# Two attention layers and routed experts: second expert matrix as the loaded operand, second attention with a semaphore for each load

## The edit

In `experts` the second product has its operands exchanged: blocks of the second matrix are loaded, the hidden values stream, and channels stand on the partitions of the result. ScalarE takes the result out with the bias added per partition (three bias tiles), the tensor engine turns it back in four blocks of 128 rows through one buffer, and VectorE scales each by the gate. In `window` the two setup blocks are gone: their work stands in the main block, each load with a semaphore of its own; batches are 8, 8, 8, 4 and 4 tiles; the list of tiles per expert is made at the end of `window`. In `attention` one widening of a table comes later.

```diff
 # attention, VectorE
-                dve.wait_ge(second_in, 32)
-                widen(ext_second, tab_second, 1.0, second_set)
                 for x in range(WW):
                     turn_keys(0, x)
+                    if x == WW // 2:
+                        dve.wait_ge(second_in, 32)
+                        widen(ext_second, tab_second, 1.0, second_set)
...
 # window
-    BT = N // P
-    NBAT = NTT // BT
+    SIZES = [8, 8, 8, 4, 4]
...
+                sp.dma_start(srow[:], ssum.rearrange("h (a f) -> (h a) f", a=P // HEADS)).then_inc(rec_in, 16)
+                sp.dma_start(wp0[:], w_proj0.rearrange("(t p) n -> p t n", p=P)).then_inc(w0_in, 16)
...
+                sp.wait_ge(rec_set, 1)
+                sp.dma_start(srec.rearrange("h (a f) -> (h a) f", a=P // HEADS), srow[:]).then_inc(rec_out, 16)
+                sp.wait_ge(rec_out, 16)
                 for t in range(OS):
                     load_tile(t)
+                sp.dma_start(wv[:], qkv_w[:, 2 * C:3 * C].rearrange("(t p) n -> p t n", p=P)).then_inc(wv_in, 16)
...
-                    t = i - G_AT - BT
-                    if 0 <= t < NTT:
+                    for t in scatters.get(i, ()):
                         scatter(t)
...
-                for t in range(STEPS - G_AT - BT, NTT):
+                for t in range(START[NBAT - 1], NTT):
                     scatter(t)
...
+                list_tiles()
...
 # experts, SyncE
-                for j in range(SRING):
-                    load_weights(j)
+                load_weights(0)
                 load_tile(0)
+                for j in range(1, SRING):
+                    load_weights(j)
...
 # experts, tensor engine
-                    for t in range(TT):
-                        if q == 0 and i >= 1:
-                            pe.wait_ge(summed, TT * (i - 1) + t + 1)
+                    for c in range(CT):
+                        if q == 0 and i >= 1:
+                            pe.wait_ge(drained, CT * (i - 1) + c + 1)
                         for n, (a, b) in enumerate(PASSES):
-                            mm = pe.matmul(pd[:, t, 0:C], hr[:, a, j % RING, t * P:(t + 1) * P],
-                                           wr[:, b, j % WRING, CT:2 * CT, :],
+                            mm = pe.matmul(pd[:, c, :], wr[:, b, j % WRING, CT + c, :], hr[:, a, j % RING, :],
                                            start=(q == 0 and n == 0), stop=(q == HT - 1 and n == 2))
+                def turn_out(i, t):
+                    pe.wait_ge(drained, CT * (i + 1))
+                    pe.wait_ge(summed, TT * i + t)
+                    for c in range(CT):
+                        mm = pe.matmul(py[:, c * P:(c + 1) * P], yt[:, c, t * P:(t + 1) * P], ident[:], start=True, stop=True,
+                                       is_transpose=True)
+                    mm.then_inc(y_turned, 1)
...
                     if j >= LAG:
                         second(j - LAG)
...
+                    if j >= HT and j < NJ and LAG <= j % HT < LAG + TT:
+                        turn_out(j // HT - 1, j % HT - LAG)
...
 # experts, ScalarE
+                def drain(i):
+                    act.wait_ge(down, HT * (i + 1))
+                    if i >= 1:
+                        act.wait_ge(y_turned, TT * i)
+                    for c in range(CT):
+                        act.activation(yt[:, c], pd[:, c], ACT.Identity, bias=b2e[:, i % 3, c:c + 1]).then_inc(drained, 1)
...
+                    if i >= 1 and q == LAG - 1:
+                        drain(i - 1)
 # experts, VectorE
+                def out_rows(i, t):
+                    dve.wait_ge(y_turned, TT * i + t + 1)
+                    if t == 0 and i >= 2:
+                        dve.wait_ge(added, 16 * TT * (i - 1))
+                    dve.tensor_scalar(yo[:, i % 2, t], py[:, 0:C], gt[:, i % 3, t:t + 1], None, ALU.mult).then_inc(summed, 1)
...
                     if j + AHEAD < NJ:
                         split_w(j + AHEAD)
+                    if i >= 1 and LAG < q <= LAG + TT:
+                        out_rows(i - 1, q - LAG - 1)
```

More of the change, by code:

```diff
@@ L910, in window @@
     P_AT, L_AT, G_AT = S_AT + 2, S_AT + 3, S_AT + 4
-    BT = N // P
-    NBAT = NTT // BT
+    IMG = N // P
+    SIZES = [8, 8, 8, 4, 4]
+    NBAT, BT = len(SIZES), max(SIZES)
+    START = [sum(SIZES[:k]) for k in range(NBAT)]
+    TILES = ROUTED_TILES
+    tile_e, tile_b, own = plan
     OS, XS, VS, RS = 3, 13, 8, 12
@@ L967, in window @@
         idx = s.sb("idx", [P, NTT, 2], U32)
+        count_i = s.sb("count_i", [P, 32], I32)
+        count = s.sb("count", [P, 32])
+        counts = s.sb("counts", [P, EXPERTS])
+        steps = s.sb("steps", [P, 8])
+        te = s.sb("te", [P, EXPERTS + 1])
+        cx = s.sb("cx", [P, EXPERTS + 1])
+        over = s.sb("over", [P, EXPERTS, 8])
+        ge = s.sb("ge", [P, TILES, EXPERTS + 1])
+        blk = s.sb("blk", [P, 3, TILES])
         m0 = s.ps("m0", [P, 512])
@@ L993, in window @@
         xg_out = [s.sem(f"xg_out{i}") for i in range(RS)]
[L994 to L1080, removed]
+        counted, listed = s.sem("counted"), s.sem("listed")
         STEPS = NTT + G_AT
@@ L1086, in first_count, with chosen, batch_of @@
             return max(0, min(NTT, i - at))
-        def chosen(k, steps):
-            return (CHOOSE + PLACE) * k + steps
+        def chosen(k, n):
+            return (CHOOSE + PLACE) * k + START[k] + n
+        def batch_of(t):
+            return max(k for k in range(NBAT) if START[k] <= t)
         def batch_at(i):
             t = i - G_AT
-            return t // BT if 0 <= t < NTT and t % BT == BT - 1 else None
+            return next((k for k in range(NBAT) if t == START[k] + SIZES[k] - 1), None)
         def batches_before(i):
-            return first_count(i, G_AT) // BT
+            return sum(START[k] + SIZES[k] <= first_count(i, G_AT) for k in range(NBAT))
+        scatters = {}
+        for k in range(NBAT - 1):
+            first, n = START[k] + SIZES[k] + G_AT, SIZES[k + 1]
+            for t in range(START[k], START[k] + SIZES[k]):
+                scatters.setdefault(first + (t - START[k]) * n // SIZES[k], []).append(t)
         with nc.Block() as block:
@@ L1111, in load_tile @@
                     sp.dma_start(sin[:, t % OS], srec[:, tok]).then_inc(tile_in[t % OS], 16)
+                sp.dma_start(srow[:], ssum.rearrange("h (a f) -> (h a) f", a=P // HEADS)).then_inc(rec_in, 16)
+                sp.dma_start(wp0[:], w_proj0.rearrange("(t p) n -> p t n", p=P)).then_inc(w0_in, 16)
+                for k, b in enumerate((b_proj0, qkv_b[2 * C:3 * C], proj_b)):
+                    sp.dma_start(brow[:, k], b.rearrange("(o n) -> o n", o=1).broadcast_to([P, C])).then_inc(row_in, 16)
+                sp.wait_ge(rec_set, 1)
+                sp.dma_start(srec.rearrange("h (a f) -> (h a) f", a=P // HEADS), srow[:]).then_inc(rec_out, 16)
+                sp.wait_ge(rec_out, 16)
                 for t in range(OS):
                     load_tile(t)
+                sp.dma_start(wv[:], qkv_w[:, 2 * C:3 * C].rearrange("(t p) n -> p t n", p=P)).then_inc(wv_in, 16)
+                for t in range(CT):
+                    for a in range(2):
+                        sp.dma_start(wqk[:, t, a, :, 0:HD], qkv_w[t * P:(t + 1) * P, a * C:(a + 1) * C].rearrange(
+                            "p (h d) -> p h d", d=HD)).then_inc(wqk_in, 16)
+                sp.wait_ge(zer, 6)
+                for odd in range(2):
+                    sp.dma_start(bqk[ROWS[odd]], qkb[odd]).then_inc(bq_in, 16)
+                    sp.dma_start(kb[ROWS[odd], 0, 0, :, 0:MEM], mem_t.rearrange("d (t s) k -> s d t k", s=2)[odd]).then_inc(mem_in, 16)
+                    sp.dma_start(wp1[ROWS[odd]], proj_w.rearrange("(t s p) n -> s p t n", s=2, p=HD)[odd]).then_inc(w1_in, 16)
+                sp.dma_start(vp[0:MEM, 0], mem).then_inc(mem_in, 16)
+                sp.dma_start(gw[:], gate_w.rearrange("(t p) n -> p t n", p=P)).then_inc(gate_in, 16)
+                sp.dma_start(gb[:], gate_b.rearrange("(o n) -> o n", o=1).broadcast_to([P, EXPERTS])).then_inc(gate_in, 16)
                 for i in range(STEPS):
@@ L1122, in _ @@
                 sp.wait_ge(x2_out, 16 * NTT)
+                sp.wait_ge(listed, 1)
                 for k in range(RS):
@@ L1158, in scatter @@
                 def scatter(t):
-                    pool.wait_ge(placed, t // BT + 1)
-                    if t % BT == 0:
-                        pool.wait_ge(token_set, t + BT)
+                    k = batch_of(t)
+                    pool.wait_ge(placed, k + 1)
+                    if t == START[k]:
+                        pool.wait_ge(token_set, t + SIZES[k])
                     for side in range(2):
@@ L1165, in scatter @@
                                                 row[:, t % RS, :], None).then_inc(xg_out[t % RS], 16)
-                bias_in(0)
+                wide = head_of[:].rearrange("h t p -> h (t p)")
+                pool.memset(wide, 1.0).then_inc(made, 1)
```

(248 more changed lines are left out.)

120 lines of the change are left out of this document (27 added, 93 removed).

## The computation

```python
x = x + attention_with_relative_tables(group_norm(x))     # layer 0, 4 images of 32x32 tokens, 384 channels, 8 heads
t = tokens(x)                                             # 4096 tokens of 384
t = t + windowed_attention(layer_norm(t))                 # 64 memory rows, band of 64 keys
u = layer_norm(t)                                         # routed experts: 4 experts, hidden 1536, the best 2 of each token
masked = top2(softmax(u @ gate_w + gate_b)); masked /= masked.sum(-1)
y_e = gelu(u @ w1[e] + b1[e]) @ w2[e] + b2[e]
t = t + sum_e masked[:, e] * y_e
```

## Where the time went without the edit

| | |
|---|---|
| median of 3 runs | 3713.12 us (3711.99 to 3714.22) |
| the profiled execution, its time and span | 3717.65 us, 3715.7 us |
| busy: tensor engine / VectorE / ScalarE / GpSimd | 90% / 54% / 41% / 40% |
| mean granted clock of the tensor engine | 0.952 |
| the windows view, 1960 to 2600 us (second attention): tensor engine | 617.47 of 640 us busy |
| the windows view, 2764 to 3660 us (experts): tensor engine, granted clock | 885.47 of 896 us busy, 1.00 |

### Profiler output for the unedited kernel

The page is one execution under the profiler, slowest core; times in us unless marked ns, Lnnn a source line. Parts: engine busy times, 40 slices in busy tenths (PEclk is TensorE's granted clock), DMA queues, the critical chain, the costliest instruction groups (busy, mean ns, idle before and its releaser), DMA issues. The chain is left out here.

```text
span 3715.7 us, 68375 instructions
## 1 busy us (share of the span) xinstructions
PE 3333.4 (90%) x25798; PEld 2462.5 (66%) x25798; DVE 1990.7 (54%) x3694; ACT 1529.2 (41%) x3147; POOL 1504.4 (40%) x1269
## 2 busy tenths in 40 slices
PE   5968989898989899999949999999499999999998
PEld 4834656566656565666634665566388888888887
DVE  5143666666666766665633444434355555555554
ACT  2125646464655655543613554455222222222221
POOL 0003535252524353533512333444445555555554
PEclk9976999999999999997969999999799999999999
DMA  4357373545445373633331011111244445444542
GB/s 163 127 161 199 101 183 112 154 135 148 137 146 142 136 166 109 167 78 80 89 70 35 27 33 40 48 37 38 96 128 124 124 113 137 124 124 113 137 128 64
DMA packets 344740, 415.66 MB, mean 112 GB/s; under 512 B 87240, under 2 KB 307640, under 8 KB 339824
## 3 DMA queue, kind: packets, MB, share of 16 engines
q1 hardware_dynamic: 329376, 383.50, 36.1%
q0 software_dynamic: 15040, 27.80, 4.0%
HBM read 287.92 MB, written 151.95 MB: 118 GB/s over the span
## 5 line engine op out<-in xcount | busy, mean ns | idle before, releaser
L1722 POOL TENSOR_TENSOR wr<-stage,wr 128x768 fp32r<-128x768 f32 x228 | 432.2, 1946 | 447.5 <-DVE wr L1868 447.5
L1774 PE MATMUL pd<-wr,hr 128*128 128x384 f32 x2736 | 518.0, 337 | 11.1 <-DVE yo L1889 11.1
L1762 PE MATMUL pu<-xb,wr 128*128 128x512 f32 x2052 | 517.3, 396 | 1.4 <-DVE xb L1881 1.4
L717 POOL TENSOR_TENSOR pr<-ug,wt 128x768 f32<-128x768 f32 (+5 forms) x192 | 200.3, 1043 | 782.2 <-DMA ug<-us 378.6
L1774 PEld LDWEIGHTS pd<-wr,hr 128*128 128x128 f32 x2736 | 485.1, 188 | 36.1 <-issue 18.0
L1762 PEld LDWEIGHTS pu<-xb,wr 128*128 128x128 f32 x2052 | 379.8, 188 | 72.0 <-DVE xb L1881 1.8
L1814 ACT ACTIVATE hs<-pu,b1e 128x512 f32<-128x512 f32 x228 | 157.5, 691 | 654.4 <-PE pu L1762 654.4
L870 ACT ACTIVATE pt<-ptp 128x512 f32<-128x512 f32 x512 | 275.0, 588 | 364.0 <-PE ptp L611 363.7
L755 DVE CUSTOM_DVE_ANT_0 pr<-ps_s,pr 128x1024 f32<-128x1024 f32 x256 | 313.0, 1224 | 187.2 <-PE ps_s L598 178.4
L1903 DVE CAST hr<-hs 128x512 fp32r<-128x512 f32 x228 | 177.2, 777 | 329.7 <-ACT hs L1814 329.6
L713 POOL TENSOR_TENSOR pr<-ug,wt 128x32 f32<-128x32 f32 (+5 forms) x192 | 200.4, 1044 | 374.7 <-PE rtp L626 372.2
(11 more groups left out here) (231 smaller groups left out, 5504.1 us busy)
## 6 DMA issues: line engine op xcount, KB each, us to landing
stage<-in_w SPq DMA_DIRECT2D x456, 192.0 KB, 2.6
ug<-us SPq DMA_DIRECT2D x1024, 60.0 KB, 2.1
us<-kk SPq DMA_DIRECT2D x96, 480.0 KB, 2.5
xg<-blank SPq DMA_DIRECT2D x132, 196.0 KB, 3.0
tvx<-tve SPq DMA_DIRECT2D x120, 192.0 KB, 3.3
xr<-xg SPq DMA_DIRECT2D x19, 784.0 KB, 4.4
qg<-qs SPq DMA_DIRECT2D x128, 96.0 KB, 2.8
us<-pt SPq DMA_DIRECT2D x16, 480.0 KB, 2.6
```

The costliest lines, as they stand in the source:

```text
L1722: pool.tensor_tensor(wr[:, LO, j % WRING], stage[:, j % SRING], wr[:, HI, j % WRING].bitcast(F32), ALU.subtract).then_inc(w_lo, 1)
L1762: mm = pe.matmul(pu[:, j % RING, :], wr[:, a, j % WRING, c, :], xb[:, i % 2, b, c, :], start=(n == 0), stop=(n == 3 * CT - 1))
L1774: mm = pe.matmul(pd[:, t, 0:C], hr[:, a, j % RING, t * P:(t + 1) * P], wr[:, b, j % WRING, CT:2 * CT, :], start=(q == 0 and n == 0), stop= ...
```

## Timing with the edit

Run time went up by 1.1%.

The change makes the kernel slower by 1.1%: 3751.38 us median (3750.01 to 3758.80, 4 runs) against 3712.55 us, a ratio of 1.0108 with a 95% interval of 1.0091 to 1.0126. The profiled execution took 3758.80 us, its span is 3757.1 us.

A forecast was written before the change was run, and what follows sets the result against it. The prediction took the tensor engine to set the end, running without a gap in the experts. It summed 3713 + 91 (longer tiles and drain) - 19 - 14 - 4 = 3767 us, range 3735 to 3795.

The forecast's parts named there:

- Idle of about 1.5 us, three times a tile: Experts: turning row block 1, 2 or 3 waits for VectorE's scaling behind the weight cast; tensor engine idle about 1.5 us each.
- The turning itself, 1.4 us a tile: Experts: twelve transposes turn each tile's output back on the tensor engine, up to 0.15 us each, estimated 1.4 us pipelined.
- The streamed columns are equal, so a block saves 0.03 us: Experts' second product: 12x384 and 9x512 both stream 4608 columns; a block saves about 0.03 us, 0.4 us per tile.
- 0.7 us of stall at the old tile's border goes: Experts, tile boundary: some 0.7 us of tensor engine stall per tile disappears, leaving each tile about 4.8 us longer.
- Five us in the last drain: End of the experts: the last drain grows by 5 us, besides 86 us over 18 tiles.
- The ends of the second attention give back 19 and 14 us: Second attention: earlier first matmul saves 19 us; fewer end scatters (10), tile list and earlier first tile (9), extra batch costs 5.
- A last 4 us in the sum: The forecast sum subtracts a final 4 us; the prediction names no place in the kernel for it.
- The other side: faster if the turning hides, 3692 us: Experts: if the turning hides, only its own 25 us is paid, about 3692 us; chance of faster 0.13.

## Afterwards

### Why the prediction was right

The prediction was 3767 us with a range of 3735 to 3795; it came to 3751. The main cause is the one it named: with the operands exchanged, each tile's output is turned back through one buffer, and the scaling that frees the buffer stands in VectorE's order behind a weight cast that waits for the matmuls just before the next turning. The tensor engine, which bounds the experts, therefore stands still 54 times for 1.34 us. With only the scaling moved ahead in VectorE's order, the kernel took 3667.4 us instead of 3751.4: the waits cost 84 us, more than the whole loss of 39.

- *Idle of about 1.5 us, three times a tile.* Right. The prediction counted from the moment at which the engine could go on. Counted like that it is 1.50 us: the turning came 3.54 us after the product ahead had begun, where without a wait the next row comes after 2.04. The profile shows 1.34 us as idle because it counts from the end of a row, 0.16 us later. By the length of a block with a turning (5.97 us with the wait, 4.45 without) a wait costs 1.52 us, 82 us in all where the prediction took 81. The position decides: with the scaling just ahead of the cast the wait was 0.55 us and the kernel took 3707 us. The Trainium skill, in "TensorE: Matmul & The Clock Gate", section "Architectural detail: the array is 16× 32×32, not 1× 128×128", says that VectorE's queue is strict first in, first out; the trace agrees: VectorE sat idle for 0.23 us ahead of the cast while the scaling's input had lain ready for some 4 us.
- *The turning itself, 1.4 us a tile.* Right: a block with a turning and no wait took 4.45 us against 4.08, so 1.5 us for four.
- *The streamed columns are equal, so a block saves 0.03 us.* Mis-sized: this is the term that brought the time below 3767, with 15 of the 16 us. A plain block fell from 4.19 to 4.08 us, and one in which the next tile's inputs are turned from 4.62 to 4.56: some 22 us over 228 blocks, where the prediction took about 7. The second product fell from 2.11 to 2.04 us, and the first, which wasn't changed, from 2.08 to 2.04. With the old product put back alone the block was 4.19 us again, so it is the form of the product. From the Trainium skill, same page, section "Back-to-back issue gap", the form for a lone matmul gives as an estimate 216 ns for 512 columns and 162.5 ns for 384, or 1.94 us for nine and 1.95 for twelve, no difference; the trace doesn't agree: it shows 227 and 175 ns at a granted clock of 1.00, and the measurement decides.
- *0.7 us of stall at the old tile's border goes.* Right: 11.1 us in 17 waits before, none after.
- *Five us in the last drain.* Right: the part behind the last product grew from 16.4 to 22.4 us.
- *The ends of the second attention give back 19 and 14 us.* Right: its first matmul came 9.9 us after its first load instead of 29.6, and from the last routing to the first expert matmul it took 34 instead of 53 us (10 by the scatters, the rest from them to the first turning of the experts' inputs, 16.2 instead of 25.8 us); one more batch and the rest in between cost 3 us. The stage fell by 35.8 us, and with the old product put back alone the kernel took 3679 us, 35 below the kernel before.
- *A last 4 us in the sum.* The prediction took them off without a row that carries them; up to the second attention the two profiles differ by 1.4 us, and four later profiles with one and the same code there by up to 12, so no run here shows the term.
- *The other side: faster if the turning hides, 3692 us.* With the scaling moved ahead it does hide, and the time was 3667: the turning was still paid, some 27 us, and the faster block paid most of it back. The 3692 don't come out of the prediction's own terms either: its sum without the 81 us of waits is 3686.

### What to carry to other kernels

When a result passes through a single buffer between two engines, look at what stands ahead of the instruction that frees it, in its own engine's order: a wait there for the very work that precedes the next use puts the whole chain on the bounding engine, though the freeing instruction had nothing to wait for. Moving one instruction earlier was worth 84 us here. A change of several parts should be timed by stages: 36 us won in one stage hid behind 78 us lost in the next, and the lost part had its own gain buried in it.

### What had not been expected of the hardware

Equal columns are not equal time. Nine fp32r matmuls of 512 columns took 2.04 us and twelve of 384 took 2.11 us, and the nine-matmul product next to them, unchanged, took 2.08 us beside the twelve and 2.04 us beside nine. A weight load shows 188 ns in both forms, less than the 227 ns from one 512-column matmul to the next and more than the 175 ns of a 384-column one. Whether the loads set the pace was not tried.

The length of the first attention differs between executions: the second attention began between 1883.1 and 1894.8 us in the four profiles of the experiments, whose code up to there is the same. So differences under some 10 us were read from stages and not from spans.
